# A mixture-of-experts layer: expert outputs scattered with addition into a DRAM table that already holds the residual

## The edit

`y_dram` becomes `sum_dram`, with one place for each token. h is written into it beforehand, and each scatter of y adds to what is there. Two scatters that may hold the same token are kept apart by waits: each of the first 24 tiles waits for the tile before it to have landed, each of the others for the tile two before it, and for the one before it too where the expert changes (a word of bits for every six tiles, made by VectorE, says where; GpSimd loads it into a register). Rows of the slot table shrink from 144 to 137 floats. At the end two DRAM-to-DRAM copies, one on SyncE's queue and one on ScalarE's, make the output.

```diff
-    ROW = D + 2 * E
-    PLACES = CHOICES + E * P + EMPTIES * P
+    ROW = D + E + 1
+    PLACES = B * S + E * P + EMPTIES * P
...
+        def copy_sums(eng, half):
+            for a in range(RING):
+                eng.wait_ge(s_placed[a], 16 * FTILES // RING)
+            at = slice(half * B // 2, (half + 1) * B // 2)
+            rows_at = slice(half * B * S // 2, (half + 1) * B * S // 2)
+            eng.dma_start(out[at, :, :].rearrange("b (q r) d -> (b q) (r d)", q=8),
+                          sum_dram[rows_at, :].rearrange("(q r) d -> q (r d)", r=S // 8)).then_inc(s_out, 16)
...
+            def h_out(p, count, done):
+                sp.wait_ge(s_h2, 2 * (p + count))
+                j, b = 2 * p // B, 2 * p % B
+                sp.dma_start(sum_dram[0:B * S, :].rearrange("(b j p) d -> j p b d", j=2, p=P)[j, :, b:b + 2 * count, :],
+                             h[:, 2 * p:2 * p + 2 * count, :]).then_inc(done, 16)
+            for p in range(0, EARLY_SEQS, 2):
+                h_out(p, 2, s_h_out[0])
...
             pad(sp)
+            h_out(EARLY_SEQS, SEQS - EARLY_SEQS, s_h_out[1])
...
-            for c in range(TILES // Y_TILES):
-                at = c * Y_TILES * P
-                for k, dst in enumerate((y_first, y_second)):
-                    sp.dma_start(dst[:, c * Y_TILES:c * Y_TILES + Y_TILES, :],
-                                 y_dram[k * B * S + at:k * B * S + at + Y_TILES * P, :]
-                                 .rearrange("(j p) d -> p j d", p=P)).then_inc(s_back[c], 16)
+            copy_sums(sp, 0)
...
+            def landed(n, a, i, back):
+                b = (a - back) % RING
+                pool.wait_ge(s_placed[b], 16 * (i + 1 if b == a - back else i))
+
             def place_y(n, a, i, experts):
-                if live(n, FTILES):
+                if not live(n, FTILES):
+                    return
...
+                if isinstance(n, int) and n < EARLY:
+                    if n:
+                        landed(n, a, i, 1)
                     pool.wait_ge(s_yr, n + 1)
                     take_wait()
-                    nc.gpsimd.indirect_dma_start(
-                        y_dram[:, :], bass.IndirectOffsetOnAxis(place[:, a, :], 0),
-                        y[:, a, :], None).then_inc(s_placed[a], 16)
+                else:
+                    landed(n, a, i, 2)
+                    if a == 0:
+                        after["word"] = pool.value_load(group_first[0:1, span(i - EARLY // RING, 1)], min_val=0,
+                                                        max_val=16 * (2 ** RING - 1))
+                        after["count"] = pool.snap((after["word"] & 16) + (i * 16 - 16))
+                    pool.wait_ge(s_placed[(a - 1) % RING], after["count"])
+                    pool.wait_ge(s_yr, n + 1)
+                    pool.sem_inc(s_turn, 1)
+                    if a < RING - 1:
+                        after["count"] = pool.snap(((after["word"] >> (a + 1)) & 16) + i * 16)
+                nc.gpsimd.indirect_dma_start(
+                    sum_dram[:, :], bass.IndirectOffsetOnAxis(place[:, a, :], 0),
+                    y[:, a, :], None, compute_op=ALU.add).then_inc(s_placed[a], 16)
...
-            for c in range(TILES // Y_TILES):
-                act.wait_ge(s_tot, c + 1)
-                at = c * Y_TILES % B
-                act.dma_start(out.rearrange("b (j p) d -> j p b d", p=P)[c * Y_TILES // B, :, at:at + Y_TILES, :],
-                              y_first[:, c * Y_TILES:c * Y_TILES + Y_TILES, :]).then_inc(s_out, 16)
+            copy_sums(act, 1)
...
-            for c in range(TILES // Y_TILES):
-                at = slice(c * Y_TILES, c * Y_TILES + Y_TILES)
-                dve.wait_ge(s_back[c], 16 * TOP)
-                step.done(nc.vector.tensor_tensor(y_first[:, at, :], y_first[:, at, :], y_second[:, at, :], ALU.add))
-                nc.vector.tensor_tensor(y_first[:, at, :], y_first[:, at, :], h[:, at, :], ALU.add).then_inc(s_tot, 1)
```

More of the change, by code:

```diff
@@ L201, in lm_tower_kernel @@
         top_eps = sb("top_eps", [P, 2])
-        second = sb("second", [P, E])
         table_id = sb("table_id", [TR, 1])
@@ L209, in lm_tower_kernel @@
         empty_rows = sb("empty_rows", [P, EMPTIES, ROW])
+        no_sum = sb("no_sum", [P, D])
         tok_rows = sb("tok_rows", [P, 3, D])
@@ L294, in lm_tower_kernel @@
         denom = sb("denom", [P, 2])
-        second_at = sb("second_at", [P, 2, E])
         weight = sb("weight", [P, 2, TOP])
@@ L321, in lm_tower_kernel @@
         group_experts = sb("group_experts", [P, FTILES // RING], i32)
+        first_of = sb("first_of", [P, LATER])
+        bit = sb("bit", [P, RING])
+        group_first = sb("group_first", [P, LATER // RING], i32)
         tile_row = sb("tile_row", [P, FTILES], i32)
@@ L335, in lm_tower_kernel @@
         place = sb("place", [P, RING, 1], i32)
[L338 to L341, removed]
+        rest = sb("rest", [2 * SLOT, 6 * HD])
         rest_one = rest[0:2 * SLOT, 0:3 * HD].rearrange("p (n c) -> p n c", n=3)
@@ L361, in lm_tower_kernel @@
         slots_dram = nc.dram_tensor("slots_dram", [SLOTS, ROW], f32)
-        y_dram = nc.dram_tensor("y_dram", [PLACES, D], f32)
+        sum_dram = nc.dram_tensor("sum_dram", [PLACES, D], f32)
         s_tok = sem("tokens_in")
@@ L425, in lm_tower_kernel @@
         s_groups = sem("group_experts_known")
+        s_first = sem("first_tiles_of_experts_known")
+        s_no_sum = sem("spare_sums_zeroed")
+        s_turn = sem("turns_to_add")
+        s_h_out = [sem("early_h_in_sums"), sem("late_h_in_sums")]
         s_pad_at = sem("padding_places_known")
@@ L434, in lm_tower_kernel @@
         s_meta, s_yr = sem("slot_weights_ready"), sem("y_ready")
-        s_placed = [sem(f"y_in_dram{a}") for a in range(RING)]
-        s_back = [sem(f"y_in{c}") for c in range(TILES // Y_TILES)]
-        s_tot = sem("total_ready")
+        s_placed = [sem(f"y_in_sums{a}") for a in range(RING)]
         s_out = sem("out_written")
@@ L503, in _ @@
                 .then_inc(s_empty, 16)
+            sp.dma_start(sum_dram[B * S:PLACES, :].rearrange("(n p) d -> p n d", p=P),
+                         no_sum[:, None, :].to_broadcast([P, E + EMPTIES, D])).then_inc(s_no_sum, 16)
+            def h_out(p, count, done):
[5 more added lines that the diff above has]
+                h_out(p, 2, s_h_out[0])
             sp.wait_ge(s_tiles, 1)
@@ L530, in _ @@
             slot_tiles(sp, load_ahead)
-            for a in range(RING):
-                sp.wait_ge(s_placed[a], 16 * FTILES // RING)
-            for c in range(TILES // Y_TILES):
-                at = c * Y_TILES * P
-                for k, dst in enumerate((y_first, y_second)):
-                    sp.dma_start(dst[:, c * Y_TILES:c * Y_TILES + Y_TILES, :],
-                                 y_dram[k * B * S + at:k * B * S + at + Y_TILES * P, :]
-                                 .rearrange("(j p) d -> p j d", p=P)).then_inc(s_back[c], 16)
+            copy_sums(sp, 0)
+            sp.wait_ge(s_out, 2 * 16)
         @block.gpsimd
@@ L557, in _ @@
             nc.gpsimd.memset(top_eps[:, :], TOP_EPS)
-            nc.gpsimd.memset(second[:, :], float(B * S))
             for j in range(2):
@@ L574, in _ @@
                 nc.gpsimd.memset(digit[:, r:r + 1], float(E ** r))
+                nc.gpsimd.memset(bit[:, r:r + 1], float(16 * 2 ** r))
             step.done(nc.gpsimd.memset(before[:, :], 1.0))
@@ L584, in _ @@
                            allow_small_or_imprecise_dtypes=True)
-            nc.gpsimd.iota(token_id[:, :], [[P, TILES]], base=0, channel_multiplier=1,
-                           allow_small_or_imprecise_dtypes=True)
+            nc.gpsimd.iota(token_id[:, :].rearrange("p (j b) -> p j b", j=2), [[P, 2], [S, B]], base=0,
+                           channel_multiplier=1, allow_small_or_imprecise_dtypes=True)
             nc.gpsimd.iota(tile_id[:, :], [[1, FTILES]], base=0, channel_multiplier=0,
@@ L592, in make_padding @@
                 step.done(nc.gpsimd.memset(empty_rows[:, :, :], 0.0))
-                nc.gpsimd.iota(pad_rows[:, :, D + E:ROW], [[P, E], [0, E]], base=CHOICES, channel_multiplier=1,
+                nc.gpsimd.memset(no_sum[:, :], 0.0)
+                nc.gpsimd.iota(pad_rows[:, :, D + E:ROW], [[P, E], [0, 1]], base=B * S, channel_multiplier=1,
                                allow_small_or_imprecise_dtypes=True)
-                nc.gpsimd.iota(empty_rows[:, :, D + E:ROW], [[P, EMPTIES], [0, E]], base=CHOICES + E * P,
+                nc.gpsimd.iota(empty_rows[:, :, D + E:ROW], [[P, EMPTIES], [0, 1]], base=B * S + E * P,
                                channel_multiplier=1, allow_small_or_imprecise_dtypes=True).then_inc(s_pads, 1)
@@ L638, in weigh @@
                 pool.wait_ge(s_mask, p + 1)
-                step.add(nc.gpsimd.tensor_tensor(second_at[:, :, :], chosen[:, :, 1, :],
-                                                 second[:, None, :].to_broadcast([P, 2, E]), ALU.mult))
```

(58 more changed lines are left out.)

## The computation

```python
gates = jax.nn.softmax(logits, axis=-1)
vals, idx = jax.lax.top_k(gates, TOP_K)              # TOP_K = 2
vals = vals / (jnp.sum(vals, axis=-1, keepdims=True) + EPS)
...
h = jax.nn.relu(jnp.einsum('nd,edf->enf', xf, W1) + b1[:, None, :])   # 128 -> 512
y = jnp.einsum('enf,efd->end', h, W2) + b2[:, None, :]                # 512 -> 128
out = jnp.einsum('ne,end->nd', w, y)
...
h = h + _L0_ffn_ref(_layernorm(h, axis=-1), ...)
```

## Baseline

| what | us |
|---|---|
| time, median of 3 runs | 427.09 (426.95 to 429.42) |
| profiled execution: its own time | 429.47 |
| span of its records | 427.6 |
| TensorE busy | 342.4 (80% of the span) |
| VectorE, ScalarE, GpSimd busy | 317.3, 249.5, 252.1 |
| the 72 scatters of y on GpSimd | 73.8, 1024 ns each |
| eight reads of 256 KB each of both halves, to landing | 5.6 and 6.2 each |
| eight writes of 256 KB to the output, to landing | 5.1 each |

### One profiled run, no edit

The page is one execution under the profiler, slowest core; times in us unless marked ns, Lnnn a source line. Parts: engine busy times, 40 slices in busy tenths (PEclk is TensorE's granted clock), DMA queues, the critical chain, the costliest instruction groups (busy, mean ns, idle before and its releaser), DMA issues. The chain is left out here.

```text
span 427.6 us, 11659 instructions
## 1 busy us (share of the span) xinstructions
PE 342.4 (80%) x2966; PEld 293.3 (69%) x2966; DVE 317.3 (74%) x1191; ACT 249.5 (58%) x664; POOL 252.1 (59%) x552
## 2 busy tenths in 40 slices
PE   1948999988988888888886975789999999999200
PEld 1625777766766765666665765789999999899200
DVE  7486888988878877879885775868777777777154
ACT  2316777776676666766665542467777676777100
POOL 5021145877777777777776775656666666566400
PEclk9976999999999999999999896999999999999855
DMA  5085310000000000000002021232222222221297
GB/s 139 31 245 149 97 56 2 30 29 28 31 22 9 28 29 28 21 14 21 28 30 70 16 69 55 88 88 76 73 74 73 76 72 71 66 75 49 87 305 228
DMA packets 39375, 29.69 MB, mean 69 GB/s; under 512 B 4749, under 2 KB 35816, under 8 KB 39336
## 3 DMA queue, kind: packets, MB, share of 16 engines
q1 hardware_dynamic: 28568, 16.60, 14.3%
q0 software_dynamic: 4352, 9.45, 6.5%
q10 hardware_dynamic: 6416, 3.20, 2.7%
HBM read 16.50 MB, written 12.73 MB: 68 GB/s over the span
## 5 line engine op out<-in xcount | busy, mean ns | idle before, releaser
L678 POOL DMA_INDIRECT y_dram<-heads_out,place x72 | 73.8, 1024 | 23.1 <-issue 17.3
L654 POOL DMA_INDIRECT slots_dram<-rows,row_id x64 | 63.7, 996 | 19.5 <-issue 19.5
L826 ACT ACTIVATE k_prime<-ps_out,b_T 128x128 f32<-128x128 f32 x108 | 32.0, 367 | 19.0 <-PE ps_out L1551 17.1
L743 ACT ACTIVATE k_prime<-k_prime,rstd 128x512 f32<-128x512 f32 x32 | 23.1, 722 | 33.6 <-DVE k_prime L954 31.2
L826 ACT ACTIVATE k_prime<-ps_q,b_T 128x128 f32<-128x128 f32 x108 | 31.8, 365 | 17.1 <-PE ps_q L1551 15.7
L1561 PE MATMUL ps_vc<-w_tile,k_prime 128*128 128x128 f32 x288 | 39.2, 280 | 2.1 <-issue 1.3
L1455 PE MATMUL ps_out<-context,qT 128*128 128x130 f32 x256 | 37.7, 291 | 3.7 <-issue 3.3
L1561 PE MATMUL ps_oy<-w_tile,k_prime 128*128 128x128 f32 x288 | 38.9, 279 | 0.6 <-ACT k_prime L826 0.4
L1551 PE MATMUL ps_out<-sT,w_tile 128*128 128x128 f32 x288 | 39.0, 279 | 0.0
L1277 DVE COPY w_tile<-w_all 128x640 f32 x72 | 36.9, 512 | 1.8 <-issue 0.5
L1455 PEld LDWEIGHTS ps_out<-context,qT 128*128 128x128 f32 x256 | 32.2, 196 | 8.4 <-ACT context L761 4.9
(11 more groups left out here) (263 smaller groups left out, 901.4 us busy)
## 6 DMA issues: line engine op xcount, KB each, us to landing
qkv_rows<-slots_dram SPq DMA_DIRECT2D x72, 72.0 KB
w_all<-in_L_ffn_W SPq DMA_DIRECT2D x1, 2048.0 KB, 14.2
w_all<-in_L_ffn_W SPq DMA_DIRECT2D x8, 256.0 KB, 4.5
y_first<-y_dram SPq DMA_DIRECT2D x8, 256.0 KB, 5.6
y_second<-y_dram SPq DMA_DIRECT2D x8, 256.0 KB, 6.2
out<-y_first ACTq DMA_DIRECT2D x8, 256.0 KB, 5.1
y_dram<-heads_out,place POOLq DMA_INDIRECT x72
slots_dram<-rows,row_id POOLq DMA_INDIRECT x64
```

The lines of the kernel that those rows point to most:

```text
L654: nc.gpsimd.indirect_dma_start(slots_dram[:, :], bass.IndirectOffsetOnAxis(row_id[:, place_of(p, a), j, k:k + 1], 0), rows[:, place_of(p, ...
L678: nc.gpsimd.indirect_dma_start(y_dram[:, :], bass.IndirectOffsetOnAxis(place[:, a, :], 0), y[:, a, :], None).then_inc(s_placed[a], 16)
L743: nc.scalar.activation(k_prime[:, a, :], k_prime[:, a, :], ACT.Exp, scale=rstd[:, b, a:a + 1])\
L826: last = nc.scalar.activation(hT[:, a % 2, c, :], ps_up[a % 2][0][:, c * P:c * P + P], ACT.Relu, bias=b1_T[:, bass.ds(experts[0] * FC + c, ...
```

## Expected

TensorE, busy for all of 50.00 us in the later stretch, was taken as the bound, so delays handed to it stay. 427 - 12 (tail) + 20 (early waits) = 435; predicted 434 us, range 419 to 447.

## Measured

Run time went up by 12.6%.

The changed kernel takes 482.13 us (median of 10 runs, 478.51 to 486.07) against 427.56 us (10 runs) for the kernel before: 1.1261 times as long, 95% interval 1.1223 to 1.1299 (the ratio is taken without one slow run of the changed kernel, 486.07 us). The forecast was 434, range 419 to 447. The profiled execution has a span of 483.7 us where that of before has 427.6.

The account below looks back on a forecast made before the run.

Parts of the forecast that it names:

- The tail: End of the kernel: only 2 MB copied, about 12 us with start and end instead of 24.7; gain some 12 us.
- The early chain: First 24 tiles, each waiting for the landing before: 2.65 us a tile plus 0.6 for the addition; cost 20 us.
- the plain term: First 24 tiles with plain landings: 2.25 us landing, about 0.4 more, 2.65 us a tile instead of 2.04; cost 7 us.
- the ring of buffers: VectorE refills tile 29's place only after tile 23 lands at 324, against about 317.1: plain landings cost 7 us.
- The later tiles: Tiles after the first 24: two scatters in flight, about 1.6 us a tile plus some 0.2, just within TensorE's 1.9.

## Review

### Why the prediction was wrong

The main cause of the 54.6 us (56.1 between the two traces): a scatter that must wait for an earlier one is paced by that one's landing, and a landing with addition, counted from the scatter's start on GpSimd to the last increment of its semaphore, takes about 3.5 us. The scatters from tile 3 to tile 71 stretch by 65.7 us, 39.5 in tiles 3 to 23 (4.02 us a tile instead of 2.04) and 26.2 in the 48 later ones (2.44 instead of 1.90); the shorter tail gives 14.3 back. With the waits taken away by separate places for the two choices, the addition left as it is (and the sum of the two places left out), the kernel takes 429.9 us on a chip where the kernel before takes 436.1. So the waits are needed for the loss. With the waits kept and plain writes in place of additions it takes 446.7 there, 10.7 more than the kernel before, so most of the loss needs the longer landing too.

**The tail** was right. 12 us were forecast as gained, from 24.7 us of reading, adding and writing to one copy of about 12. The copies took 9.5 us after the last landing, a gain of 15.2, or 14.3 counted from the start of the last scatter, whose landing is longer now.

**The early chain**, in which each of the first 24 tiles waits for the landing of the tile before, was right as a mechanism and mis-sized. The prediction took 2.25 us for a plain landing and 0.6 for the addition, 3.25 us a tile with the restart, and a net delay of 20 us. The landing with addition measured 3.47 and the tile 4.02. (The landings of tiles 3 to 22 are 3.6 us on average.) Part of that was in the plain term already: with the same waits and plain writes the landings took 2.6 us (2.8 on average) and the tiles 3.26, so the 2.25, read from the last scatter, was too low for the first 24 tiles. Why is not shown; being in the middle of the work is not enough, since the later plain scatters of that run landed in about 2.2. The addition itself put on 0.9 us. GpSimd's own time for a scatter grew by 0.57 (1.56 us instead of 0.99), and the packets on its queue from 4352 to 12416; how much of the 0.9 either makes was not tried. The Trainium skill, "DMA: Bandwidth & Descriptors", section "Anatomy of one DMA — SWDGE (gpsimd) path", gives a transfer issued by GpSimd a fixed cost of about 2.0 us, mostly for the memory's answer to the last write, and bytes at 436 GB/s on top. For 64 KB that would be 2.15 us, an estimate from that page: the plain landing of 2.25 agrees, the 2.6 of the first 24 tiles and above all the 3.47 with addition lie above it.

Put back alone into the kernel with separate places, these waits delayed the last scatter by 38.9 us. The prediction let some 5 us vanish in the ring of buffers (with plain landings tile 23 was to be 12 us late and the cost 7) and counted on the backlog of scatters being worked off later. That did not happen: with the plain writes tiles 3 to 23 took 65.1 us instead of 40.9, and the later ones went no faster than 1.94 us a tile. But the size of a tile is the larger miss: with 4.02 us a tile and a landing of 3.47 the prediction's own reckoning gives 35 us instead of 20.

**The later tiles** are the step that failed outright: "two scatters are in flight, about 1.6 us a tile with some 0.2 for changes of expert, just within TensorE's pace of 1.9", and so no cost. They went at 2.44 and cost 26.2 us. The 1.6 is half of a landing of 2.85 us and a restart (from the landing to the start of the next scatter) of 0.3 to 0.4. Measured, the landing is 3.2 to 3.5 us and the restart about 1 us, or 1.7 at the first of every six tiles, where GpSimd also loads a word that says where the expert changes. A pair thus takes 4.5 us and more: with the wait for two tiles before alone 2.27 us a tile, with the waits at changes of expert 2.46. Part of that restart is register work, by which GpSimd finds whether it must also wait for the tile before. Work and restart do not make the loss without the long landing: with plain writes under the same waits and register work the tiles went at 1.94, and pairs started 3.33 us apart where nothing else held them (371.26 to 374.59). With additions, but with every later wait moved to a scatter that had long landed, they went at 1.91. Whether the long landing makes the loss without the long restart is open. A landing of 3.3 us with the 0.42 us of restart that the first 24 tiles have, where a spare operation on GpSimd takes the wait, would make 1.86 us a tile, an estimate from these numbers and within TensorE's pace; no run tried it. So the restart, 0.7 us and more above the assumed one, was mis-sized at least as much as the landing, 0.4 to 0.6 above.

**Not explained** are 4.5 us by which the first scatter already starts later (254.58 against 250.09), before any wait between tiles. The granted clock of TensorE between 120 and 180 us was 0.91 in this trace and 1.00 in the one of before; the clock is not needed for it, since two of the kernels with separate places, with a clock of 1.00 there, start at 254.33 and 254.42 (on another chip). All the kernels tried have the early copies of h; whether these are the cause was not tried. Nor was the changed kernel run on the chips of the experiments, so that times across chips are compared only through the kernel before.

The Trainium skill, "DMA: Bandwidth & Descriptors", section "Rules for kernel authors", says that an adding transfer reads its destination and writes it later, and that a write landing in between is lost. By that rule the waits could not simply be dropped. No run here shows it: where waits were taken away, the two choices of a token had separate places.

### What to carry to other kernels

A transfer that is waited for in a chain costs its whole landing at every link, however small its share of busy time, and the landing has to be read in the stretch and for the kind of transfer that will stand there: here 2.2 us for a plain scatter in the later tiles, 2.6 in the first 24, 3.5 with addition. With one transfer in flight the pace here was the landing plus the restart, with two about half of that; before trading a fixed tail for a wait per tile, compare this with the pace of the engine that bounds the stage. Read the restart too: what the waiting engine still does between a landing and the next scatter took 0.42 to 1.7 us here. Separate destinations kept the waits away and let the same adding scatters go at 1.91 us a tile, but the two halves must then be summed, which these runs left out.

### What the runs showed of the hardware that was not expected

An indirect scatter of 128 rows of 512 bytes with addition takes 1.56 us of GpSimd instead of 0.99, about 144 packets on the queue instead of 32 (4352 over 136 scatters before; now 12416 less 2048 of the other 64 scatters, over 72), and lands 3.47 us after its start, where a plain one under the same waits takes 2.6. From a landing that was waited for to the next scatter it took 0.42 us where a spare operation on GpSimd takes the wait, 0.84 where GpSimd's queue takes it, 1.05 with a shift and a mask behind the wait, and 1.6 to 1.7 with the load of a word as well. The addition as such did not slow TensorE: with additions and no waits between tiles its stretch from 300 to 350 us was busy for all of 50.00 us.
